# Masks once in one orientation, second keys ahead of the first scores, the down weights' load between two stack halves, the last two steps reordered

## What was changed

- Masks: one load of 2 MB in step -2, key index on the partitions, instead of one load of all masks and eight of both orientations. Two VectorE operations in step -1 make all addends. The transposed scores take the mask as the stationary operand against the identity, the others as the moving one. Whether anything is masked is counted by eight matmuls with a column of -1 and one reduction, in place of squares on ScalarE and a minimum on VectorE. The branch without masks comes first.
- In step 0 both key projections of group 1 and the count come ahead of the first scores, and their parts are split and stored first.
- The load of W_con into `down_x` moves from the end of step 1 to between the two stack halves that step 1 loads. The stored positions are written in two pieces.
- Step 6: the value products and the up blocks are in another order. Step 7 does 8 of the 12 up mixes and grows the down blocks at its end, and issues step 8's first scores ahead of its own output product. Step 8 does the last 4 mixes and makes the products in another order: turned blocks, two down products, then the two turned up pieces. Up mixes alternate between VectorE and GpSimd.

```diff
--- before.py
+++ after.py
...
+        all_masks = x_all[:, BATCHES // 2:, :].bitcast(I32).rearrange("p (b c) (d n) -> p (b c d) n", c=1, n=P)
...
-        mask_add = [sb(f"mask_add{r}", [P, 2, GB, P], BF16) for r in range(2)]
+        late_masks = sb("late_masks", [P, BATCHES // 2, P], BF16)
         neg_max = sb("neg_max", [P, GB, 2, HH])
...
-        (w_vh, w_vl, ch, cl, mask_raw, w1h, w1l) = region(
-            "value_mem", [weight, weight, tokens, tokens, ((2, GB, P), I32)], [((KD, HID), F32R)] * 2)
+        (w_vh, w_vl, ch, cl, early_masks, w1h, w1l) = region(
+            "value_mem", [weight, weight, tokens, tokens, ((BATCHES // 2, P), BF16)], [((KD, HID), F32R)] * 2)
+        mask_add = [early_masks, late_masks]
...
-        PRODUCT_TURNS = (0, 1, 3, 4, 6)
+        PRODUCT_TURNS = (0, 1, 3, 5, 7)
+        BLOCKS_TURNED, DOWN_MADE, UP_TURNED = 0, (1, 2), (3, 4)
         N_PAIR = len(MIX_UP)
         DOWN_MIX_TURNS = (1, 1, 1, 1, 1, 2, 2, 2, 3)
-        UP_MIX_TURNS = (1, 3, 4, 6, 7, 9, 10, 12, 12)
+        UP_MIX_TURNS = {"up mixes": (2, 3, 4, 5, 6, 7, 8, 8, 8), "products": (9, 10, 11, 12, 12, 12, 12, 12, 12)}
...
                 return N_PAIR // 4 * (maxima.n - 2) + (DOWN_MIX_TURNS[i] if i >= 0 else 0)
-            return UP_MIX_TURNS[i] if i >= 0 else 0
+            return UP_MIX_TURNS[butterfly][i] if i >= 0 else 8 if butterfly == "products" else 0
...
-            if butterfly not in ("down mixes", "up mixes"):
+            if butterfly not in ("down mixes", "up mixes", "products"):
                 return []
...
         flat = "p a b -> p (a b)"
-        made_pieces = [(w1h[:, k, :], w1l[:, k, :]) for k in range(KD)]
-        made_pieces += [(blocks[1 - last_block].rearrange(flat), None)]
+        made_pieces = [(blocks[1 - last_block].rearrange(flat), None)]
         made_pieces += [tuple(w[:, c:c + HC // 2, :].rearrange(flat) for w in (w2h, w2l)) for c in (0, HC // 2)]
...
                             sp.wait_ge(w_split, 4)
+                            sp.wait_ge(pos_stored, 64)
                             load_ones(1)
...
                         load_x(project.n + 1, (project.start + 1) % 2)
+                    if project and project.start == 0:
+                        sp.dma_start(all_masks.rearrange("p b n -> p (b n)"), masks).then_inc(all_masks_in, 16)
                     if butterfly == "up blocks":
...
                         store_parts(value, (2, 3))
-                    if maxima:
+                    if maxima and attend:
                         move_max(maxima, 0)
...
                         load_stacks(value, attend, 0)
+                    if maxima and not attend:
+                        move_max(maxima, 0)
                     if maxima:
                         move_max(maxima, 1)
+                    if maxima and maxima.start == 1:
+                        sp.dma_start(down_x[:], w_con).then_inc(wc_in, 16)
                     if value:
...
                     g = project
-                    if g:
-                        wait_apart(sp, mask_ready, g.n)
-                        sp.dma_start(mask_raw.rearrange("p s b n -> p (s b n)"),
-                                     masks[bass.ds(g.n, 1)].rearrange("g p s n -> p (g s n)"))\
-                            .then_inc(mask_in, 16)
                     if g and g.start + 1 < G:
...
                         sp.wait_ge(pos_split, 1)
-                        for side in range(2):
-                            sp.dma_start(pos_scr[side].rearrange("a g h n -> (g h) a n"),
-                                         posp[:, side]).then_inc(pos_stored, 16)
+                        store_positions(0, 2)
                     if g:
...
                         store_parts(g, (0, 1))
+                    if project and project.start == 1:
+                        store_positions(2, G)
                     if maxima and maxima.start == 0:
                         sp.wait_ge(masked_ready, 1)
-                    if maxima and maxima.start == 1:
-                        sp.dma_start(down_x[:], w_con).then_inc(wc_in, 16)
                     if butterfly == "up blocks":
...
-                sp.dma_start(all_masks.rearrange("p (g n) -> p g n", g=G),
-                             masks[:, :, 0].rearrange("g p n -> p g n")).then_inc(all_masks_in, 16)
                 for t, src in ((mixw[0], up_mix), (mixw[1], down_mix), (upb, up_bias)):
...
                 def step(butterfly, maxima, attend, project, value):
-                    if project and project.start == 1:
-                        act.wait_ge(all_masks_in, 16)
-                        nc.scalar.activation(mask_squares, all_masks, ACT.Square).then_inc(squares_done, 1)
                     for i in range(2 * GB):
...
                     mix_start(butterfly, maxima, 2 * GB)
+                    if butterfly == "up blocks":
+                        take_blocks(0)
                     if value:
...
                         take_values(value, 0)
-                    if butterfly == "up blocks":
-                        take_blocks(0)
-                    if value:
+                    if value and butterfly != "up blocks":
                         take_values(value, 1)
-                    if butterfly == "up blocks":
-                        take_blocks(1)
                     if attend:
...
                             act.wait_ge(pair_full[c], at(pair_table, "attn", attend) + 1)
-                            nc.scalar.activation(ah[:, c, :], PAIR_BANK[c], ACT.Copy).then_inc(a_high, 1)
+                            nc.scalar.activation(attn_parts(butterfly)[0][:, c, :], PAIR_BANK[c], ACT.Copy).then_inc(a_high, 1)
                     if butterfly == "products":
...
                     if butterfly == "up blocks":
+                        take_blocks(1)
+                        take_values(value, 1)
...
                         dve.wait_ge(x_in[project.start % 2], 16 * (round_of(project) + 1))
+                    keys_ahead = value and maxima and not attend
+                    if keys_ahead:
+                        for n in (2, 3):
+                            make_rest(value, n)
+                        dve.wait_ge(masked_full, 1)
+                        nc.vector.tensor_reduce(most_masked[:], TURN[0:GB, :], AX_X, ALU.max).then_inc(most_found, 1)
+                        dve.wait_ge(most_found, 1)
+                        nc.vector.tensor_scalar(masked[:], most_masked[:], 0.0, None, ALU.is_gt).then_inc(masked_ready, 1)
                     for i in range(2 * GB):
...
                                 grow_blocks(0, k)
-                        if butterfly == "products" and i == 0:
+                        if butterfly == "products" and i == 5:
                             mixed(dve, "up mixes", 2 * N_PAIR, N_PAIR - 1)
                             nc.vector.tensor_tensor(hid_bias[:], pre[:, :, DM], upb[:], ALU.add).then_inc(bias_ready, 1)
-                        if butterfly == "products" and i == 0:
-                            for k in range(1, BLOCK_STAGES):
-                                grow_blocks(1, k)
-                        if butterfly == "products" and i - 1 in PRODUCT_TURNS and i != 4:
+                        if butterfly == "products" and i - 1 in PRODUCT_TURNS[1:]:
                             split_product_low(PRODUCT_TURNS.index(i - 1))
...
                         normalise(attend, GB - 1)
+                        high, low = attn_parts(butterfly)
                         for c in range(2):
...
-                            dve.wait_ge(squares_done, 1)
-                            nc.vector.tensor_reduce(row_least[:], mask_squares, AX_X, ALU.min).then_inc(least_found, 1)
-                    if value:
...
-                        dve.wait_ge(mask_in, 16 * (value.n + 1))
-                        nc.vector.tensor_scalar(mask_add[value.start % 2][:], mask_raw[:], 0.0, MASKED,
-                                                ALU.is_equal, ALU.mult).then_inc(mask_ready, 1)
-                    if project:
+                            dve.wait_ge(all_masks_in, 16)
+                            for n in range(2):
+                                nc.vector.tensor_scalar(mask_add[n][:], all_masks[:, BATCHES // 2 * n:BATCHES // 2 * (n + 1)],
+                                                        0.0, MASKED, ALU.is_equal, ALU.mult).then_inc(mask_ready, 1)
                         for n in range(2):
...
-                nc.vector.tensor_scalar(row_masked[:], row_least[:], 0.0, None, ALU.is_equal).then_inc(rows_found, 1)
-                dve.wait_ge(masked_full, 1)
-                nc.vector.tensor_scalar(masked[:], TURN[:, 0:GB], -2.0, None, ALU.mult).then_inc(masked_ready, 1)
                 pipeline(dve, step)
...
             def _(pe):
...
+                def score_half(slot, count, g, i, rows, transposed, with_masks):
...
+                    r = g.start % 2
+                    half, n = divmod(g.n, G // 2)
```

(146 more changed lines are left out.)

16 lines of the change are left out of this document (6 added, 10 removed).

## The program it belongs to

```python
def attention(query, keys, values, ..., mask):          # 16 heads of 16
    Q, K, V = query @ W_q.T, keys @ W_k.T, values @ W_v.T
    scores = einsum('bhqd,bhkd->bhqk', Q, K) / 4 - slope[h] * (query_pos - key_pos)
    scores = where(mask == 0, -inf, scores)
    e = exp(scores - max(scores))
    return (e / (1 + sum(e))) @ V @ W_o.T

def ffn(x):                                             # 256 -> 1024 -> 256
    h = butterfly(x @ W_exp + b_exp, up_weights)        # 10 stages each
    h = butterfly(gelu(h + up_bias), down_weights)
    return h @ W_con + b_con + down_bias

x = x + attention(layernorm(x), ctx, ctx, ..., mask)
x = x + ffn(layernorm(x))
```

## Where the time went without the edit

| what | before |
|---|---|
| median of 3 runs | 532.82 us (531.75 to 532.99) |
| the profiled execution: its time, its span | 533.5 us, 531.7 us |
| PE, PEld busy | 460.1 us (87%), 387.1 us (73%) |
| DVE, ACT, POOL busy | 321.5 us (60%), 290.3 us (55%), 179.7 us (34%) |
| DMA | 65.56 MB, mean 123 GB/s |

### One profiled run, no edit

How to read it: one execution, slowest core, us unless ns; L and a number is a source line. 1 busy time by engine, 2 the same in 40 slices (tenths; PEclk the granted TensorE clock), 3 DMA queues, 4 the chain that set the end, 5 groups by cost and what they waited for, 6 DMA issues and landing times. The chain is left out here.

```text
span 531.7 us, 11116 instructions
## 1 busy us (share of the span) xinstructions
PE 460.1 (87%) x4202; PEld 387.1 (73%) x4202; DVE 321.5 (60%) x655; ACT 290.3 (55%) x534; POOL 179.7 (34%) x314
## 2 busy tenths in 40 slices
PE   0854849966999999999888689799999999999996
PEld 0633637855877878787665476689999899999985
DVE  5974937664688797867648654445444535544442
ACT  2551336625777686776448546446544554655351
POOL 4331524226657585773306600112030303203010
PEclk9976978996999999999998879999999999999999
DMA  8979997992897979799792000001010110101011
GB/s 294 288 199 195 286 186 237 197 258 107 176 233 204 198 234 191 210 190 254 214 194 58 4 1 2 0 2 39 0 39 0 39 39 0 39 0 39 1 39 41
DMA packets 30943, 65.56 MB, mean 123 GB/s; under 512 B 5186, under 2 KB 22338, under 8 KB 27458
## 3 DMA queue, kind: packets, MB, share of 16 engines
q1 hardware_dynamic: 30900, 64.97, 48.4%
HBM read 47.00 MB, written 17.56 MB: 121 GB/s over the span
## 5 line engine op out<-in xcount | busy, mean ns | idle before, releaser
L836 DVE TENSOR_REDUCE neg_max<-psum 128x4 f32<-128x512 f32 x128 | 81.9, 682 | 39.3 <-PE psum L1031 38.4
L1343 PEld LDWEIGHTS psum<-attend_mem,attend_mem 128*128 128x128 f32 x768 | 98.0, 191 | 3.3
L1343 PE MATMUL psum<-attend_mem,attend_mem 128*128 128x256 f32 x768 | 100.2, 283 | 0.0
L1297 DVE TENSOR_TENSOR attend_mem<-odd_stack_mem,attend_mem 128x512 fp32r<-128x512 f32 x64 | 48.4, 756 | 83.2 <-ACT attend_mem L1283 83.2
L1331 PE MATMUL psum<-project_mem,value_mem 128*128 128x512 f32 x384 | 96.2, 392 | 1.4 <-PEq L470 1.4
L1282 ACT ACTIVATE odd_stack_mem<-psum,hid_bias 128x512 f32<-128x512 f32 x64 | 44.2, 690 | 86.7 <-PE psum L1331 85.2
L1331 PEld LDWEIGHTS psum<-project_mem,value_mem 128*128 128x128 f32 x384 | 69.1, 189 | 13.7 <-issue 1.6
L686 ACT ACTIVATE exps_mem<-psum 128x512 f32<-128x512 f32 x128 | 68.8, 591 | 16.9 <-PE psum L1031 16.9
L1263 POOL TENSOR_TENSOR odd_stack_mem<-x_all,bias_sum 128x1024 f32<-128x1024 f32 x8 | 19.2, 2399 | 153.3 <-DMA out_x<-odd_stack_mem 134.4
L1031 PE MATMUL psum<-odd_stack_mem,odd_stack_mem 102*128 102x128 bf16 (+1 forms) x512 | 44.1, 229 | 12.4 <-ACT exps_mem L686 9.1
L1031 PE MATMUL psum<-attend_mem,attend_mem 102*128 102x128 bf16 (+1 forms) x512 | 45.4, 229 | 10.3 <-issue 7.1
(11 more groups left out here) (105 smaller groups left out, 748.3 us busy)
## 6 DMA issues: line engine op xcount, KB each, us to landing
part_scr<-project_mem SPq DMA_DIRECT2D x32, 384.0 KB, 6.5
attend_mem<-part_scr SPq DMA_DIRECT2D x16, 384.0 KB
odd_stack_mem<-part_scr SPq DMA_DIRECT2D x16, 384.0 KB
x_all<-in_x SPq DMA_DIRECT2D x8, 512.0 KB, 7.7
project_mem<-in_ctx_t SPq DMA_DIRECT2D x8, 512.0 KB, 9.7
value_mem<-in_masks SPq DMA_DIRECT2D x8, 512.0 KB, 9.1
attend_mem<-part_scr SPq DMA_DIRECT2D x16, 256.0 KB
odd_stack_mem<-part_scr SPq DMA_DIRECT2D x16, 256.0 KB
```

What stands on the lines that cost most here:

```text
L836: nc.vector.tensor_reduce(neg_max[:, n, b, 4 * q:4 * q + 4], SLOT[slot][:, q, :].rearrange("p (h n) -> p h n", n=P), AX_X, ALU.max, negate ...
L1297: nc.vector.tensor_tensor(gl[:, buf], gf[:, buf], gh[:, buf].bitcast(F32), ALU.subtract)\
L1343: last = nc.tensor.matmul(Y[b // 2][:, (b % 2) * DM:(b % 2 + 1) * DM], t[:, c % HID_BUFS, tok], w[:, c, :], start=(c == 0 and i == 0 and b ...
```

## A guess before measuring

Transfers were taken to bound the kernel up to about 150 us, TensorE's pace later. Terms 10 + 7 + 1.5 + 4 = 22.5 us, less 1.5 for the w_con megabyte, gave 511.8, predicted as 512 us (504 to 521).

## On the chip

The kernel now needs 3.0% less time.

| what | before | after |
|---|---|---|
| median of 5 runs | 532.82 us (531.75 to 534.66) | 517.60 us (513.49 to 518.76) |
| ratio, 95% interval | | 0.9696 (0.9651 to 0.9742) |
| the profiled execution: its time, its span | 533.5 us, 531.7 us | 513.49 us, 511.7 us |
| PE, PEld busy | 460.1, 387.1 us | 453.9, 383.5 us |
| DVE, ACT, POOL busy | 321.5, 290.3, 179.7 us | 314.8, 286.6, 185.2 us |

The kernel is 15.2 us faster, 3.0%. The execution profiled after the change was the fastest of its five, so the two spans differ by 20.0 us; the traces are read for where the time went, the repeated runs for how much.

A forecast was written before the change was run, and what follows sets the result against it.

The forecast's parts named there:

- that term: Step 2: with the W_con load between the stack halves it falls from 41.0 us to 30 or 31, gaining 10 us.
- the second gap: Between steps 0 and 1: TensorE's 7.1 us standstill shrinks through keys ahead of the scores; step 1 starts 7 us earlier.
- The counting matmuls: Eight matmuls added with the keys ahead of the scores, estimated to cost 1 to 3 us.
- The megabyte's price: Step 1's loads: 1.5 us taken off because the W_con megabyte delays the second stack half where the DMA is full.
- Step 1's clock: Step 1: a better clock takes 1 to 2 us off its 32.0 us, 1.5 in the sum.
- The tail: From 241 to 340 us: reordered products and spread mixes give back 4 us, not all 18.

## Review

### Why the prediction was right, and where it was wrong

512 us were forecast (504 to 521), 517.6 were measured: faster, as said, with a gain of 15.2 us in place of 21. Differences between the changed kernels below are known to about 3 us.

**The main cause.** It is the place of one 1 MB load. Before, SyncE issued the load of W_con at the end of step 1, at 112.1 us, and it landed 10.7 us later. ScalarE's first mix of step 2 waited 9.6 us for it, the exponentials stood behind the mix in ScalarE's program, and TensorE's next scores stood still 8.9 us for a bank that those exponentials free (the kernel before, ScalarE's timeline and then TensorE's: start, length, instruction, idle before it and who ended it):

```profile
122.88 0.91 ACT L751 ACTIVATE down_tmp<-down_x,mixw 128x256 f32<-128x256 f32 x2 [9.61 <-DMA down_x<-in_w_con]
123.69 1.06 ACT L686 ACTIVATE exps_mem<-psum 128x512 f32<-128x512 f32 x2
...
124.41 1.01 PE L1031 MATMUL psum<-odd_stack_mem,odd_stack_mem 105*128 105x128 bf16 x8 [8.91 <-ACT exps_mem L686]
126.20 1.08 PE L1046 MATMUL psum<-exps_mem,values 128*32 128x128 f32 x16
...
132.37 0.64 PE L1046 MATMUL psum<-exps_mem,values 128*32 128x128 f32 x16
```

With that load alone moved between step 1's stack halves in the old kernel, 533.6 us became 524.2, ratio 0.9833; with that load alone put back in the new kernel the gain shrank from 3.0% to 1.2%. So 9 to 10 of the 15 to 16 us are its own. The forecast put it at 10 us. It also had the load landing before step 2: it landed at 108.6 us, 1.7 us after the step's start, and ScalarE's first mix came at 110.5 us, so it was early enough by 1.9 us.

**The clock after the stall** was part of that term. In the old trace TensorE runs from 124 us at its lower level, 1.2 of 2.4 GHz, after the 8.9 us of standstill: 32 of the matmuls with the exponentials took 2.1 us there (two groups of 16 in 1.08 and 1.01 us) and 0.64 us for each 16 from 132 us on. With the load moved the whole step was at full clock (1.00 against 0.88), so that 41.4 us became 30.6, 1.8 more than the standstill alone. The Trainium skill says in "TensorE: Matmul & The Clock Gate", section "What's actually happening", that the throttled state is the default one and activity releases it; the trace agrees, at half clock behind the standstill and at full clock where there was none.

**The wrong step: the second gap.** Between steps 0 and 1 TensorE stood still 7.1 us. The forecast took 7 us off there, from the key projections ahead of the first scores, by which the key parts would be stored some 8 us earlier, and from fewer masks in a full DMA. After the change the standstill was 7.2 us, and what was gained is what step 0 ended earlier, 1.7 us. Two things went otherwise.

The first is a wait that came in. The projections did move, into idle time (39.3 to 42.2 us). But TensorE then came to the second half of group 0's stack before it had landed, and waited 3.6 us for it instead of 0.3 (TensorE's timelines, before and after):

```profile
56.45 0.39 PE L1026 MATMUL psum<-mask_add,ident_bf 128*128 128x512 bf16 x1 [0.29 <-DMA attend_mem<-pos_scr]
```

```profile
55.49 0.39 PE L1038 MATMUL psum<-value_mem,ident_bf 128*128 128x512 bf16 x1 [3.65 <-DMA attend_mem<-pos_scr]
```

The second is that group 1's stacks came hardly earlier. GpSimd had split their key parts by 45.8 us instead of 59.7. SyncE issued the store of these parts only 3.5 us earlier, at 53.4 us instead of 56.9, since it stood behind the store of the positions (5.4 us to issue) and a load of tokens (3.4 us). The two stores then took 9.0 and 9.4 us to land instead of 5.9 and 4.0. And the loads of the stacks, which wait for the first of them, went out at 62.43 us instead of 62.78:

```profile
53.36 3.00 SPq L495 DMA_DIRECT2D part_scr<-project_mem  x2
...
62.43 1.24 SPq L518 DMA_DIRECT2D odd_stack_mem<-part_scr  x3
```

```profile
56.85 3.25 SPq L486 DMA_DIRECT2D part_scr<-project_mem  x2
...
62.78 1.25 SPq L508 DMA_DIRECT2D odd_stack_mem<-part_scr  x3
```

(SyncE's timelines, after and before.) The DMA's share was 0.99 between 36 and 62 us after the change and 1.02 before, at 251 and 242 GB/s. Earlier data went into a line that was full already. Where 1.1 MB of other transfers were taken out ahead of them, SyncE issued the stores by 52.8 us, they took 14.8 to 15.5 us to land, and the loads went out at 60.6 us.

Step 1 began at 75.4 us instead of 77.0 in one execution, and at 77.2 and 78.6 in two others with the same opening. With the keys put back behind the scores, and the first row maxima moved ahead of the stacks again as before, the kernel took 515.0 us, ratio 0.9669 against 0.9696: no slower. The two were not put back apart. Of the term that was put at 7 us nothing is left that these runs can measure. Without it the forecast's own sum gives 518.8 us; that 517.6 lies in the range says nothing for this step.

**What holds that start** was followed up and only half settled. With 1 MB more loaded ahead of the stacks step 1 began at 81.9 us in the one execution profiled, the slowest of five, but the median stayed at 517.3 us; with 1.1 MB less it began at 75.6 us and the median was 515.1. The direction fits a full line of transfers. The size does not come out of these runs, in which the opening alone varies by 3 us.

Order plays a small part. The move of the first row maxima, 6 KB a transfer, was put behind the next group's first stack half. SyncE issued it from 65.7 us on, and it released TensorE at 75.4; but by the trace's semaphore events that stack half had landed only 0.7 us ahead of it, at 74.6 us. With the maxima ahead of the stacks again TensorE began step 1 at 71.4 us, and then waited 5.2 us for the stack. The Trainium skill says in "DMA: Bandwidth & Descriptors", section "Queues, rings and completion order", that each DMA engine takes its descriptors in ring order and that a transfer's semaphore is raised only after the engine's earlier writes; the trace agrees, with 6 KB that took over 8 us.

What ended the standstill in the old kernel stays open. There the maxima went ahead of the stacks too, and yet the first scores of step 1 began at 77.0 us; with the W_con load alone moved they began at 75.9 us, 2.4 us before the stack was there. For both the profile shows nothing that they waited for. The change also puts the branch without masks first, and that was not tried by itself.

**The counting matmuls,** estimated at 1 to 3 us against the change, took 1.9 us (eight of them, 42.1 to 44.0 us) in time in which TensorE would have waited for the first stack anyway, and cost nothing.

**The megabyte's price,** 1.5 us off for delaying the second stack half, did not show in step 2, which ran at 30.6 us. With the load alone moved, step 1 was 0.8 us longer, but TensorE's wait for a stack in it, 1.3 us, ended at 78.3 us, and the load was issued only at 99.8.

**Step 1's clock** was to give 1 to 2 us and gave 0.6 (32.1 to 31.5 us, clock 0.91 to 0.93). That is no more than the step varies: with the same opening it took 31.2 and 32.1 us in two other executions.

**The tail,** put at 4 us, came out: with the old order of the last three steps put back the kernel took 522.4 us, 4.3 us more by the ratios. In that kernel's trace step 6 took 34.0 us against 31.2, and steps 7 and 8 took 64.3 against 62.5. In the old kernel step 6 was 35.0 us, so one more microsecond of it belongs to something else in the change.

**Not in the forecast:** steps 3 to 5 fell from 30.3 to 29.7 us each. Before, the scores of a new step waited four times, 1.0 us in all, for VectorE's last addition of the step ahead, and every step had a mask conversion of 0.68 us on VectorE in front of it; after, the conversions are gone and so is this wait:

```profile
PE psum L1031 <- DVE x_all L1003: 1.0, 4, 0.3
```

(the kernel before, TensorE's waits, 150 to 245 us). With the W_con load alone moved and the masks as before, the wait is still there (1.1 us, 4 times). That this conversion is the cause is argued from the order on VectorE and was not tried by itself; and the waits make up only about half of the 1.8 us that the three steps gained.

### What to carry to other kernels

Look at what else stands in an engine's program behind an instruction that waits for a transfer. Here a background load that nothing urgent needed stalled ScalarE, then TensorE, then its clock, and one line's place was worth 9 to 10 us of 533. Where the DMA's share is near 1.00, as here, data that are ready earlier may gain nothing: compare the time at which the dependent load is issued, not the time at which its data are computed. And a stretch of idle time that is filled can come back as a wait at the next transfer.

### What the runs showed of the chip

The same kernel's time went with the mean granted clock from run to run: the five runs after the change took 513.49 us at 0.975, 515.86 at 0.969, 517.60 at 0.965, 517.62 at 0.959 and 518.76 at 0.959, where the kernel before kept within 531.75 and 534.66 us. A single profile can stand 4 us off the median of its kernel, more than several of the parts measured here; with 1 MB more loaded, one stood 5.9 us off.

Transfers issued into the full line landed late. The same two stores of key parts took 4.0 and 5.9 us to land when they were issued from 56.9 us on, 9.0 and 9.4 us when they were issued from 53.4 us on, and 11.5 to 11.8 us with 1 MB more ahead of them. A small transfer fared no better: 6 KB issued from 65.7 us on released its reader at 75.4 us.
